# Attention from mirrored score blocks, with the context divided instead of the probabilities, and the f16 parts of the probabilities made on GpSimd

## The edit

- Only the part of a score block on and right of the diagonal is computed: 512, 384, 256 and 128 columns for the four blocks. The blocks left of it are written into the same bank by transposes of what was kept (mirror).
- VectorE copies each whole block from PSUM to SBUF and takes its row maximum in the same instruction (keep_score). ScalarE computes the exponentials of a block once for the row sums alone (sum_row).
- The row maxima are spread over a bank by four transposes (spread_maxes); VectorE subtracts them from the kept blocks (shift), so that by symmetry they are already the turned rows, and ScalarE computes the exponentials again (probs). GpSimd makes the f16 part (probs_hi) and the remainder (probs_lo) of each of the four.
- The probabilities aren't divided. The inverse sums are spread in the same way, copied to SBUF by ScalarE (keep_spread) over the third kept block, and VectorE multiplies the context by them (scale_context). GpSimd adds it to the rows (add_context).
- The whole normalised y is made by VectorE (y_whole) instead of ScalarE. The orders of the engines within a step change with it; turn_h(1) now waits for keep_spread, and keep_spread waits for three probs_lo.

```diff
...
@@ -630,23 +637,58 @@
                     G.tensor_scalar(W["shift"][:, n, c:c + 1], W["moments"][:, n, c, 0:1], -1.0, scale,
                                     ALU.mult, ALU.mult).then_inc(norm_ready[n], 1)
+                def probs_hi(j):
+                    pool.wait_ge(probs_ready, LC * t + j + 1)
+                    pool.sem_inc(pool_held, 1)
+                    G.tensor_copy(W["p_hi"][:, j, :], W["score"][:, j, :]).then_inc(p_hi_ready, 1)
+                def probs_lo(j):
+                    pool.wait_ge(p_hi_ready, LC * t + j + 1)
+                    G.tensor_tensor(W["p_lo"][:, j, :], W["score"][:, j, :], W["p_hi"][:, j, :], ALU.subtract)\
+                        .then_inc(p_lo_ready, 1)
+                def x_low(c):
+                    pool.wait_ge(x_hi_ready, HC * a + c + 1)
+                    G.tensor_tensor(W["x_lo"][:, c, :], W["whole"][:, c, :], W["x_hi"][:, c, :], ALU.subtract)\
+                        .then_inc(x_lo_ready, 1)
+                def add_context(c):
+                    pool.wait_ge(context_scaled, HC * t + c + 1)
+                    pool.sem_inc(pool_held, 1)
+                    G.tensor_tensor(row(t, c), W["score"][:, c, :], row(t, c), ALU.add).then_inc(h2_ready, 1)
+                def y_low(c):
+                    pool.wait_ge(y_whole_ready, HC * t + c + 1)
+                    pool.wait_ge(y_hi_ready, HC * t + c + 1)
+                    G.tensor_tensor(W["y_lo"][:, c, :], W["whole"][:, c, :], W["y_hi"][:, c, :], ALU.subtract)\
+                        .then_inc(y_lo_ready, 1)
+                if t is not None:
+                    probs_hi(0)
+                    probs_lo(0)
+                    probs_hi(1)
+                    probs_lo(1)
                 if a is not None:
-                    for c in range(HC):
-                        norm(a, 0, c)
-                    for c in range(HC):
-                        pool.wait_ge(x_hi_ready, HC * a + c + 1)
-                        G.tensor_tensor(W["x_lo"][:, c, :], W["whole"][:, c, :], W["x_hi"][:, c, :], ALU.subtract)\
-                            .then_inc(x_lo_ready, 1)
+                    norm(a, 0, 0)
+                if t is not None:
+                    probs_hi(2)
+                    probs_lo(2)
+                    probs_hi(3)
+                    probs_lo(3)
+                if a is not None:
+                    norm(a, 0, 1)
+                    x_low(0)
+                    x_low(1)
                     if isinstance(a, int) and a == 0:
                         load_ups(ups[FIRST_UPS:])
                         pool.dma_start(W["down"][:], D["w2"].rearrange("e f d -> f e d")).then_inc(weights_here, DMA)
                 if t is not None:
-                    for c in range(HC):
-                        norm(t, 1, c)
-                    for c in range(HC):
-                        pool.wait_ge(y_hi_ready, HC * t + c + 1)
-                        G.tensor_tensor(W["y_lo"][:, c, :], W["whole"][:, c, :], W["y_hi"][:, c, :], ALU.subtract)\
-                            .then_inc(y_lo_ready, 1)
+                    add_context(0)
+                    norm(t, 1, 0)
+                    add_context(1)
+                    y_low(0)
+                    norm(t, 1, 1)
+                    y_low(1)
             run(pool, step)
@@ -657,49 +699,70 @@
             def step(t, u, v, a):
                 def scores(i):
                     if i == 0:
                         pe.wait_ge(xt_hi_ready, t + 1)
                     elif i == 1:
                         pe.wait_ge(xt_lo_ready, t + 1)
                     else:
-                        pe.wait_ge(exp_ready, LC * t + i)
-                    rows = slice(i * P, (i + 1) * P)
-                    bank = A[min(i, 1)][:]
+                        pe.wait_ge(score_kept, LC * t + i - 1)
+                    rows, cols = slice(i * P, (i + 1) * P), slice(i * P, L)
+                    bank = A[i % 2][:, cols]
                     for c in range(HC):
                         hi, lo = W["x_hi"][:, c, :], W["x_lo"][:, c, :]
-                        mm(bank, hi[:, rows], hi, start=(c == 0), stop=False)
-                        mm(bank, hi[:, rows], lo, start=False, stop=False)
-                        last = mm(bank, lo[:, rows], hi, start=False, stop=(c == HC - 1))
+                        mm(bank, hi[:, rows], hi[:, cols], start=(c == 0), stop=False)
+                        mm(bank, hi[:, rows], lo[:, cols], start=False, stop=False)
+                        last = mm(bank, lo[:, rows], hi[:, cols], start=False, stop=(c == HC - 1))
+                    if i == 0:
+                        last.then_inc(scores_ready, 1)
+                def mirror(i):
+                    pe.wait_ge(score_kept, LC * t + i)
+                    for r in range(i):
+                        last = transpose(nc, A[i % 2][:, r * P:(r + 1) * P], W["score"][:, r, i * P:(i + 1) * P], ident)
                     last.then_inc(scores_ready, 1)
-                def turn_probs(i):
-                    pe.wait_ge(probs_ready, LC * t + i + 1)
-                    if 1 <= i <= 2:
-                        pe.wait_ge(p_lo_ready, LC * t + i)
-                    for j in range(LC):
-                        last = transpose(nc, A[i // 3][:, j * P:(j + 1) * P], W["probs"][:, i, j * P:(j + 1) * P],
-                                         ident, start=(j == 0), stop=(j == LC - 1))
-                    last.then_inc(probs_turned, 1)
+                def spread(column, done):
+                    for i in range(LC):
+                        last = transpose(nc, A[1][:, i * P:(i + 1) * P],
+                                         W[column][:, i:i + 1].to_broadcast([P, P]), ident)
+                    last.then_inc(done, 1)
+                def spread_maxes():
+                    pe.wait_ge(score_kept, LC * t + LC)
+                    spread("row_max", maxes_spread)
+                def spread_inverses():
+                    pe.wait_ge(sums_inverse, t + 1)
+                    pe.wait_ge(shifted, LC * t + LC)
+                    spread("row_inv", inverses_spread)
                 def turn_h(c):
                     first = isinstance(a, int) and a == 0
                     if c == 0 and not first:
                         pe.wait_ge(h_here, DMA * a)
                     h = T["h_t"][:, 0, :, :] if first else W["h"][:]
-                    if t is not None:
-                        pe.wait_ge(p_lo_ready, LC * t + c + 3)
+                    if t is not None and c == 0:
+                        pe.wait_ge(score_kept, LC * t + 3)
+                    elif t is not None:
+                        pe.wait_ge(spread_ready, t + 1)
                     for m in range(M):
                         last = transpose(nc, A[c][:, m * P:(m + 1) * P], h[:, m, c * P:(c + 1) * P], ident,
                                          start=(m == 0), stop=(m == M - 1))
                     last.then_inc(x_turned, 1)
                 def context(c):
-                    if c == 0:
-                        pe.wait_ge(p_lo_ready, LC * t + LC)
                     if a is not None:
                         pe.wait_ge(x_hi_ready, HC * a + c + 1)
+                    elif c == 0:
+                        pe.wait_ge(score_kept, LC * t + 3)
+                    else:
+                        pe.wait_ge(spread_ready, t + 1)
                     for j in range(LC):
+                        if c == 0:
+                            pe.wait_ge(p_lo_ready, LC * t + j + 1)
                         hi, lo = W["xt_hi"][:, c, j, :], W["xt_lo"][:, c, j, :]
                         mm(A[c][:], hi, W["p_hi"][:, j, :], start=(j == 0), stop=False)
                         mm(A[c][:], hi, W["p_lo"][:, j, :], start=False, stop=False)
@@ -710,7 +773,7 @@
                     pe.wait_ge(ready, HC * a + HC)
                     if t is not None:
-                        pe.wait_ge(h2_ready, HC * t + n + 1)
+                        pe.wait_ge(context_scaled, HC * t + n + 1)
                     bank = A[n][:].bitcast(F16)
                     for c in range(HC):
                         for j in range(LC):
@@ -734,8 +797,8 @@
                 def router(c):
                     pe.wait_ge((yt_dve, yt_act)[c], u + 1)
-                    if c == 0 and not (isinstance(u, int) and u == 0):
-                        pe.wait_ge(result_ready, HC * u - 1)
+                    if c == 0 and not (isinstance(u, int) and u <= 1):
+                        pe.wait_ge(result_ready, HC * u - 2)
                     width = 3 * E
                     for n in range(2):
                         for k in range(LC):
@@ -773,7 +836,7 @@
                     pe.wait_ge(hidden_t_ready, HC * b + c + 1)
                     if not (isinstance(b, int) and b == 0 and c == 0):
                         pe.wait_ge(result_ready, HC * b + c)
-                    if c == 1 and u is not None:
+                    if c == 0 and u is not None:
                         pe.wait_ge(router_read, u + 1)
```

(229 more changed lines are left out.)

## What the kernel has to compute

```python
h = token_mix(x)                       # B=32, H=256 rows, L=512 columns
def attn(x):                           # x = layernorm(h), over the 512 columns
    scores = einsum('bci,bcj->bij', x, x)
    weights = softmax(scores, axis=-1)
    return einsum('bij,bcj->bci', weights, x)
h = h + attn(layernorm(h))
h = h + ffn(layernorm(h))              # 8 experts, the best 2 of each row, silu(x w1) * (x w3), then w2
```

## Baseline

| | before |
|---|---|
| time, median of 3 runs | 1143.88 us (1143.82 to 1143.9) |
| the profiled execution's own time | 1145.49 us |
| its span | 1143.7 us |
| TensorE (PE) busy | 1000.6 us, 87% of the span |
| VectorE (DVE) busy | 933.1 us, 82% |
| ScalarE (ACT) busy | 730.1 us, 64% |
| GpSimd (POOL) busy | 422.5 us, 37% |
| mean granted TensorE clock | 0.992 |

### Profiler output for the unedited kernel

One profiled execution on the slowest core, in us unless ns is written; L12 is line 12 of the kernel. 1 busy time (PEld: TensorE's weight loads), 2 busy tenths in 40 slices (PEclk: granted clock), 3 DMA queues, 4 the chain that ended last, 5 costly groups with the idle time before them and its releaser, 6 DMA issues.

```text
span 1143.7 us, 22893 instructions
## 1 busy us (share of the span) xinstructions
PE 1000.6 (87%) x6818; PEld 603.9 (53%) x6912; DVE 933.1 (82%) x2359; ACT 730.1 (64%) x1191; POOL 422.5 (37%) x618
## 2 busy tenths in 40 slices
PE   0006999948999999999999999999999999999997
PEld 0005899824555555555555555555555555555553
DVE  8998999845888887888888888888888888888875
ACT  5403666645666666767777767676677667666753
POOL 1675666563333333333333333333333333333321
PEclk9999999979999999999999999999999999999999
DMA  1001222191010001110000001100000000000001
GB/s 33 0 0 38 64 65 66 43 119 28 29 38 37 37 37 46 48 44 37 37 37 37 37 37 42 41 37 37 37 37 37 37 37 37 37 37 37 37 22 44
DMA packets 34417, 45.19 MB, mean 40 GB/s; under 512 B 12640, under 2 KB 22240, under 8 KB 34400
## 3 DMA queue, kind: packets, MB, share of 16 engines
q1 hardware_dynamic: 24912, 41.84, 10.1%
q0 software_dynamic: 9488, 3.15, 2.5%
HBM read 15.09 MB, written 16.78 MB: 28 GB/s over the span
## 4 chain that ended last, share of the span: by engine, by line
PE 54%; ACT 8%; issue 8%; DVE 6%; POOL 4%; POOLq 0%; ACTq 0%; DVEq 0%
PE bank L64 12%; PE bank L758 10%; PE bank L704 5%; PE bank L779 5%; PE bank L705 5%; PE bank L706 5%; PE bank L670 4%; PE bank L671 4%; PE bank L672 4%; ACT yt L845 3%; ACT x_hi L868 2%; DVE stats L939 2%; ACT p_hi L850 2%; POOL scale L627 2%; PE bank L742 1%
## 5 line engine op out<-in xcount | busy, mean ns | idle before, releaser
L758 PE MATMUL bank<-up,yt 128*128 128x512 bf16 x961 | 232.9, 379 | 3.4
L625 POOL TENSOR_SCALAR scale<-moments 128x1 f32<-128x1 f32 x128 | 28.5, 223 | 524.9 <-DVE moments L942 522.0
L492 PE MATMUL mix<-p,q 128*128 128x128 f32 x512 | 103.8, 285 | 102.6 <-DVE q L449 102.6
L758 PEld LDWEIGHTS bank<-up,yt 128*128 128x128 f16 x1024 | 98.8, 98 | 100.0 <-DVE hidden L999 0.6
L999 DVE SCALAR_TENSOR_TENSOR hidden<-bank,gates,silu 128x128 bf16<-128x128 f32 x512 | 140.7, 343 | 1.6 <-ACT silu L855 1.5
L492 PEld LDWEIGHTS mix<-p,q 128*128 128x128 f32 x512 | 79.2, 195 | 108.0 <-issue 107.9
L850 ACT ACTIVATE p_hi<-bank 128x512 f16<-128x512 f32 x128 | 76.1, 595 | 83.3 <-PE bank L64 79.3
L779 PE MATMUL bank<-down,hidden_t 128*128 128x512 bf16 x481 | 114.6, 379 | 3.4 <-DVE hidden_t L1007 1.7
L855 ACT ACTIVATE silu<-bank 128x512 f32<-128x512 f32 x128 | 76.4, 597 | 55.8 <-PE bank L758 55.5
L959 DVE TENSOR_TENSOR p_lo<-bank,p_hi 128x512 f16<-128x512 f32 x128 | 88.2, 689 | 18.2 <-ACT p_hi L850 17.1
L704 PE MATMUL bank<-p_hi,xt_hi 128*128 128x512 f16 x256 | 98.3, 384 | 2.8 <-ACT x_hi L868 0.5
(11 more groups left out here) (152 smaller groups left out, 2213.2 us busy)
## 6 DMA issues: line engine op xcount, KB each, us to landing
out<-h_t SPq DMA_DIRECT2D x64, 256.0 KB, 2.0
h<-h_t SPq DMA_DIRECT2D x31, 512.0 KB, 2.9
c<-in_c SPq DMA_DIRECT2D x128, 64.0 KB, 2.2
up<-in_w POOLq DMA_DIRECT2D x16, 128.0 KB, 4.4
down<-in_w POOLq DMA_DIRECT2D x1, 1024.0 KB, 10.3
h_t<-in_log_dt SPq DMA_DIRECT2D x1, 128.0 KB, 3.2
h_t<-in_w_imag SPq DMA_DIRECT2D x2, 64.0 KB, 2.7
h_t<-in_log_w_real SPq DMA_DIRECT2D x2, 64.0 KB, 2.5
```

The lines of the kernel that those rows point to most:

```text
L492: last = nc.tensor.matmul(PS[2 * p + s][:, h * P:(h + 1) * P], W[term][s][:, h, :, :].rearrange("p a1 a0 -> p (a1 a0)"), W["p"][p][:, :, s ...
L758: last = mm(F[2 * half + w][:], W["yt"][:, c, 0, k, :], W["up"][:, k, half, w, :], start=(k == 0), stop=(k == LC - 1))
```

## Expected

The prediction took a loop of waits between engines to replace TensorE as the bound: 11.3, 7.6, 2.8 and 10 us make 31.7 us a step, 4.2 us more, adding 131 us over 31 steps: 1275 us, range 1205 to 1320.

## On the chip

Slower: a run takes 18.6% more time than it did.

| | before | after |
|---|---|---|
| time, median | 1143.89 us | 1356.61 us (1355.6 to 1359.2, 4 runs) |
| ratio to before | | 1.1862 (1.1841 to 1.1882) |
| span of the profiled execution (its own time) | 1143.7 us (1145.49) | 1357.1 us (1359.2) |
| mean granted TensorE clock | 0.992 | 0.92 |

What follows compares the result with a forecast made beforehand.

Steps and rivals of the forecast that it cites:

- the price of TensorE's matmuls: On TensorE after the change: 512-column matmuls at 0.215 us each, 40 of them in the loop taking 8.6 us.
- TensorE bounds the kernel before, and its saving isn't what counts: On TensorE: busy 98.7 us of 100 before; 1.9 us of matmuls saved a step, but it would not stay the bound.
- The loop: third remainder, keep_spread, x_hi, context(0), then TensorE's order to the next scores: Across engines within a step: attention becomes one chain that buffers close into a loop, 31.7 us a step.
- From the first score product to the first probability on GpSimd: Loop part through kept blocks, mirrors, last sum, spread, shift and exponential: estimated at 11.3 us.
- GpSimd until the third remainder: Loop part on GpSimd: three rounding and remainder pairs, a normalisation and a wait for its moments, 7.6 us.
- keep_spread, keep_h and two normalising passes: Loop part behind the third remainder: two copies of 0.6 us and two passes of 0.78 us, 2.8 us.
- The rest of TensorE's order: Loop part on TensorE: both contexts and two halves of up, 8.6 us, and 24 short transposes, 1.4 us: 10 us.
- 131 us for 31 steps and nothing else: Whole kernel: each step 4.2 us longer than before, over 31 steps 131 us added.

## Looking back

### Why the prediction was right about a loop and wrong about its path and the time

The prediction said 1275 us, with 1205 to 1320 us as its range; the kernel took 1356.6 us. The main cause of the 213 us is that one step of the pipeline became a single loop of waits from engine to engine, longer than TensorE's work: with TensorE's clock held at 1.00 by added matmuls, a step still took 32.3 us against 27.5 us before. The second cause, which the prediction left out, is the clock: the loop leaves TensorE idle, its granted clock fell to 0.50 in part of each step, and that cost 50 us of the 213.

The step that failed is the price of TensorE's matmuls: the prediction put all of them at 0.215 us each and the fallen clock at nothing, while the first seven matmuls of context(0) came at 0.43 us each in the turn traced, and the clock there was 0.50 to 0.70 in each of 20 steps. It also gave nothing to the draining of the pipeline, 12 us. And it had the loop's path wrong behind context(0), which its sum hid by luck.

- **TensorE bounds the kernel before, and its saving isn't what counts.** Right. TensorE's busy time went from 98.7 to 81.7 us of 100. The 1.9 us of matmuls that each step saved were taken off an engine that then waited.
- **The loop: third remainder, keep_spread, x_hi, context(0), then TensorE's order to the next scores.** Right up to context(0), wrong behind it. The chain of waits leaves TensorE at the end of context(0) and goes through the scaling on VectorE, the addition on GpSimd, the moments and y_lo to turn_y(1), where TensorE, which had reached the next scores earlier, idles 1.74 us for it. At a clock of 1.00 the chain doesn't touch context(0) at all: it goes from keep_spread through turn_h(1), its moments, two remainders of x on GpSimd and the two additions. That keep_spread's wait for the third remainder is part of the loop was shown: with the wait moved to the first remainder the kernel took 1303.0 instead of 1356.6 us, and at the full clock 1275.1 against 1306.7 us, with 16 and 22 matmuls a step added to hold it. The ten that only the latter has, ahead of turn_h(1) and context(0), are nowhere on its chain from 400 to 1200 us.
- **From the first score product to the first probability on GpSimd, said 11.3 us.** 11.9 us in the trace, from 817.42 to 829.34 us.
- **GpSimd until the third remainder, said 7.6 us.** 7.6 us, from 829.34 to 836.97 us. A rounding was put at 0.56 us and took 0.61, a remainder at 1.16 us and took 1.157, and the wait for VectorE's moments ahead of the normalisation was put at 0.8 us and took 0.85.
- **keep_spread, keep_h and two normalising passes, said 2.8 us.** 2.6 us, from 803.39 to 805.95 us.
- **The rest of TensorE's order, said 10 us.** This is the term that was mis-sized most: 11.5 us, from 805.95 to 817.42 us. It was 40 matmuls at 0.215 us, the distance of the kernel before, whose clock never fell in its steady part. The first seven of context(0) came at 0.43 us each, 7 x 0.215 = 1.5 us more. Those seven are on the chain; the experts' matmuls, context(1) and the first scores behind them are not.
- **The clock in all steps.** The granted clock from 400 to 1200 us was 0.92 in mean. Ten added matmuls a step, in two idle times, brought it to 0.95 and the kernel from 1356.6 to 1332.4 us; twelve more brought it to 1.00 and 1306.7 us, with a step of 32.3 instead of 34.0 us. So 1.66 us a step, 51 us in 31 steps, was the clock's. The Trainium skill, in "TensorE: Matmul & The Clock Gate", section "HAM oscillation — how this bites in real kernels", reckons the time lost as the throttled time multiplied by 1 - 1.2/2.4, so half of it. By that rule a mean of 0.92 over a step would cost up to 0.08 x 34.0 = 2.7 us, an estimate. The runs gave back 1.66 us; that part of the slow time fell where TensorE wasn't on the loop would explain the difference, and is not shown.
- **131 us for 31 steps and nothing else.** The 31 steps account for 201 us; the other 12 us came behind the last step's copy of the turned x, where the span runs on for 64.5 us instead of 52.3. The prediction gave them no term.

The sum of what was missing: 51 us of clock, 12 us of the draining, and (32.3 - 31.7) x 31 = 19 us of the loop itself make the 82 us between 1275 and 1357. That the forecast loop of 31.7 us comes within 2% of the 32.3 us measured at the full clock is in part luck, for the two go by different paths behind keep_spread. The range of 115 us had no room for a fallen clock.

What the loop of 32.3 us consists of, as far as the runs took it apart at a clock of 1.00: the wait of keep_spread for the third remainder 0.94 us (1306.7 to 1275.1 us); GpSimd's four remainders, narrowed with that wait already moved from 1.157 to about 0.31 us each, 1.44 us (1275.1 to 1228.9 us), less than the 4 x 0.85 = 3.4 us of work taken away. The amount of GpSimd's work alone doesn't set the step, since moving the wait took no work away. That leaves 29.9 us, still 2.4 us over the kernel before, some 75 us in 31 steps, which no run took apart. In the trace of that last kernel TensorE is busy 251 of 260 us, 16 added matmuls (3.4 us) a step with it, and the chain goes through TensorE's order from the spread of the maxima to turn_h(1), then through the moments, the two remainders of x, the two additions and VectorE's passes to the kept scores. Ten of the added matmuls, 2.2 us, stand on that chain; whether they lengthen the step was not measured. Putting the addition of the context back on VectorE, 0.69 us instead of 1.27, changed nothing that could be measured (1354.8 us): the second scaling starts only behind the last matmul of context(1) in either kernel, so that only one of the two additions was shortened on the way to turn_y(1). The Trainium skill, in "GPSIMD Engine Reference", section "4.1 Engine selection", has GpSimd about twice as slow as VectorE on two-input operations; these two durations, 1.27 and 0.69 us, agree at 1.8.

### What to carry to other kernels

When a change takes work off the engine that is full and spreads it over others, lay the new waits out as one turn of the pipeline and add them up: here that sum, 31.7 us against 32.3 measured at the full clock, told more than any busy share, though part of its closeness was luck. Follow more than one branch through the turn: an edit or a change of the clock moved the chain to a branch that the sum didn't have. Where the sum says that TensorE will idle, price its matmuls behind each idle time at the lower clock as well, and let the range hold that; an edit that shortens the loop can lose its gain to the clock, as 1297.5 us against 1228.9 us with added matmuls shows. And in a loop through several engines, look for a wait that exists only because of which buffer was reused: here a copy into the third block instead of the first was worth 54 us, and 32 us of it with the clock held at 1.00.

### What the runs showed of the hardware

- Useless matmuls made the kernel faster: 22 more of 512 columns in a step, 4.7 us of work at 0.215 us each, in TensorE's idle times, brought 1356.6 to 1306.7 us.
- The granted clock fell to 0.50 behind idle pieces of only 1 to 2 us: in the changed kernel after idle times of 1.15 and 1.17 us with 0.66 us of work between them, and in the kernel with the earlier copy and the narrow remainders after idle times of 1.35 and 1.74 us. The place of the fall moves: at the start of context(0) the clock was 0.50 to 0.70 in each of 20 steps of the changed kernel and 1.00 in each of 20 steps once the copy waited for the first remainder, and then it fell to 0.50 behind turn_y(1). It isn't the same in every step: the same view has 1.00 throughout 800 to 834 us for the kernel with the narrow remainders alone, whose mean from 400 to 1200 us is 0.95.
- Two edits, the earlier copy and the narrow remainders, each made the kernel faster (1303.0 and 1287.3 us) and took 1297.5 us together, more than the better one alone. The mean granted clock was 0.89 against 0.95; with the clock held at 1.00 by added matmuls the pair took 1228.9 us.
